# A buffer of their own for the transposed probability blocks of odd batches in a cross-attention loop

**Profiler page.** How to read it: one execution, slowest core, us unless ns; L and a number is a source line. 1 busy time by engine, 2 the same in 40 slices (tenths; PEclk the granted TensorE clock), 3 DMA queues, 4 the chain that set the end, 5 groups by cost and what they waited for, 6 DMA issues and landing times.

```text
span 1705.1 us, 37712 instructions
## 1 busy us (share of the span) xinstructions
PE 1610.4 (94%) x15500; PEld 1339.3 (79%) x15500; DVE 1140.9 (67%) x1556; ACT 638.4 (37%) x1593; POOL 225.1 (13%) x300
## 2 busy tenths in 40 slices
PE   5899999999999999887999999999799999999999
PEld 4677777777777777767888898888688888888887
DVE  3666677777777777777677778787685555545533
ACT  2655555555555554446422232322222222222221
POOL 1000000000000000122112121211032022202200
PEclk9999999999999999999999999999999999999999
DMA  6144334333333334554121212112322112112100
GB/s 223 38 112 112 109 105 108 107 107 108 109 107 107 107 109 112 155 187 168 44 70 37 68 43 56 55 49 62 89 56 62 57 30 75 49 44 54 44 31 25
DMA packets 120304, 144.61 MB, mean 85 GB/s; under 512 B 11936, under 2 KB 85792, under 8 KB 118944
## 3 DMA queue, kind: packets, MB, share of 16 engines
q1 hardware_dynamic: 120224, 143.52, 29.3%
HBM read 67.97 MB, written 25.17 MB: 55 GB/s over the span
## 4 chain that ended last, share of the span: by engine, by line
PE 64%; DVE 15%; DMA 8%; SPq 6%; ACT 3%; issue 3%; POOL 0%; DVEq 0%; ACTq 0%
PE project L348 30%; PE project L1329 14%; SPq L621 5%; PE scores L1818 3%; PE scores L1816 3%; PE project L1818 3%; PE project L1816 3%; DMA cross_probs_t<-cross_scores 3%; ACT cross_scores_probs L945 2%; DVE cross_row_max L1071 2%; DMA cross_probs_t<-cross_scores_probs 2%; DVE cross_scores_probs L1088 2%; DVE cross_scores_probs L420 2%; DMA x<-cross_x 2%; PE project L1438 2%
## 5 line engine op out<-in xcount | busy, mean ns | idle before, releaser
L1329 PE MATMUL project<-ff_xt,w_ternary 128*128 128x512 f32 x1024 | 253.1, 389 | 0.0
L1329 PEld LDWEIGHTS project<-ff_xt,w_ternary 128*128 128x128 f32 x1024 | 192.1, 188 | 40.0 <-issue 0.2
L1339 ACT ACTIVATE hidden<-project,b_sb 128x512 f32<-128x512 f32 x128 | 88.2, 689 | 339.5 <-PE project L1329 339.5
L945 ACT ACTIVATE cross_scores_probs<-cross_scores_probs,exp_bias,logit_scale 128x128 f32<-128x128 f32 x256 | 123.0, 482 | 138.3 <-DVE exp_bias L1076 138.3
L348 PE MATMUL project<-self_xt_hi,self_w_hi 128*128 128x256 f32 x512 | 149.3, 292 | 4.9 <-DVE self_xt_lo L543 3.9
L348 PE MATMUL project<-self_xt_lo,self_w_hi 128*128 128x256 f32 x512 | 146.2, 285 | 0.0
L348 PE MATMUL project<-self_xt_hi,self_w_lo 128*128 128x256 f32 x512 | 146.0, 285 | 0.0
L945 ACT ACTIVATE cross_probs<-cross_scores,exp_bias,logit_scale 128x128 f32<-128x128 f32 x256 | 122.9, 483 | 24.3 <-DVE exp_bias L1076 24.3
L348 PE MATMUL project<-ctx_hi,cross_w_hi 128*128 128x512 f32 x256 | 105.6, 412 | 15.4 <-DVE ctx_lo L1101 15.4
L348 PE MATMUL project<-cross_w_hi,ctx_hi 128*128 128x512 f32 x256 | 105.5, 412 | 0.0
L348 PEld LDWEIGHTS project<-self_xt_hi,self_w_hi 128*128 128x128 f32 x512 | 99.6, 194 | 7.4 <-issue 5.4
(11 more groups left out here) (172 smaller groups left out, 3988.0 us busy)
## 6 DMA issues: line engine op xcount, KB each, us to landing
ctx_raw<-in_ctx SPq DMA_DIRECT2D x64, 256.0 KB, 3.9
cross_probs_t<-cross_scores_probs SPq DMA_DIRECT2D x128, 128.0 KB, 2.6
cross_probs_t<-cross_scores SPq DMA_DIRECT2D x128, 128.0 KB, 2.9
cross_xt_raw<-in_x_t SPq DMA_DIRECT2D x64, 128.0 KB, 2.5
cross_x<-in_x SPq DMA_DIRECT2D x32, 256.0 KB, 2.8
x<-cross_x SPq DMA_DIRECT2D x32, 256.0 KB, 2.7
self_x<-x SPq DMA_DIRECT2D x32, 256.0 KB, 2.8
self_x_norm<-self_blocks_t SPq DMA_DIRECT2D x64, 128.0 KB, 2.7
```

The costliest lines, as they stand in the source:

```text
L945: last = nc.scalar.activation(c_p[buf][:, cols], c_s[buf][:, cols], ACT.Exp, bias=exp_bias[:, buf, g:g + 1], scale=logit_scale[:, parity(u ...
L1329: last = nc.tensor.matmul(PJ[m % 2][:], w1_q[:, c, cols], x_t[parity(v)][:, c].rearrange("p n a r -> p (n a r)"), start=(c == 0 and x_t is ...
L1339: nc.scalar.activation(h_raw[:, m % 2, :], PJ[m % 2][:], ACT.Relu, bias=b1_sb[:, m:m + 1]).then_inc(h_relu, 1)
```

**Timings so far.**

| what | before |
|---|---|
| time, median of 3 runs | 1709.46 us (1706.53 to 1710.1) |
| the profiled execution: its time, its span | 1706.86 us, 1705.1 us |
| PE busy (TensorE matmul) | 1610.4 us, 94% |
| DVE busy (VectorE) | 1140.9 us, 67% |
| ACT busy (ScalarE) | 638.4 us, 37% |
| granted TensorE clock, mean | 0.989 of full speed |
| shares of the chain that ended last | PE 64%, DVE 15%, DMA 8%, SPq 6% |

**Computes.**

```python
def xattn(Q, K, V, mask, W_Q, W_K, W_V, W_O):     # 16 heads of 32
    q, k, v = split(Q @ W_Q.T), split(K @ W_K.T), split(V @ W_V.T)
    e = einsum('bhqd,bhkd->bhqk', q, k) / sqrt(32)
    w = softmax(where(mask, -inf, e), axis=-1)
    return merge(einsum('bhqk,bhkd->bhqd', w, v)) @ W_O.T
# x: (64, 64, 512), ctx: (64, 512, 512), all float32
x = x + xattn(layernorm(x), ctx, ctx, mask, ...)
x = x + self_attention(layernorm(x), ...)          # top-k of 64 among 64 keys, with biases
x = x + ternary_ffn(layernorm(x), W1, b1, W2, b2)  # 512 -> 2048 -> 512, relu
```

**Modification.** The blocks of odd batches are written to a region of SBUF that the self attention uses only later (`self_q_t`, its second half), and the gather reads them there. The wait for the gather of batch q - 2 moves, for odd batches, from the mask addition to the transpose. Even batches stay as they are, and so does the order of steps on every engine.

```diff
+        c_blocks = [c_s[0], sq_t[:, 1].rearrange("p c b s -> p (c b s)")]
...
             def probs_gather(u, q):
...
                 for a in range(4):
                     e.dma_start(c_pt[q % 2][:, 256 * a:256 * a + 256],
-                                c_s[q % 2][32 * a:32 * a + 32, :]).then_inc(C.pt_in[q % 2], 16)
+                                c_blocks[q % 2][32 * a:32 * a + 32, :]).then_inc(C.pt_in[q % 2], 16)
...
             def maxima(u, q):
...
-                wait(e, C.pt_in[q % 2], total(u, 128, 64 * (q // 2)))
+                if q % 2 == 0:
+                    wait(e, C.pt_in[0], total(u, 128, 64 * (q // 2)))
...
             def probs_blocks(u, q):
                 wait(e, C.p_norm, total(u, 4, q + 1))
+                if q % 2:
+                    wait(e, C.pt_in[1], total(u, 128, 64 * (q // 2)))
                 nc.vector.transpose(
-                    c_s[q % 2].rearrange("p (j i r) -> p i j r", j=4, r=32),
+                    c_blocks[q % 2].rearrange("p (j i r) -> p i j r", j=4, r=32),
                     c_p[q % 2].rearrange("p (i j k) -> p i j k", j=4, k=32)).then_inc(C.p_t, 1)
```

**After the run.** Run time went down by 1.5%.

The changed kernel takes 1680.32 us (median of four runs, 1678.48 to 1684.07) against 1707.99 us (1701.63 to 1710.1, four runs) of the kernel before. The ratio is 0.9847, 95% interval 0.9814 to 0.988: 26 us less, give or take 6 us. The profiled execution took 1678.48 us with a span of 1676.7 us, 28.4 us less than before.

A forecast was written before the change was run, and what follows sets the result against it. The prediction took TensorE to bound the cross loop. Two of its waits, 16 us and 8 us over 15 units, should vanish: 1709.5 - 24 = 1685.5 us, predicted as 1686 us, between 1681 and 1695, with chance 0.94 for faster.

The forecast's parts named there:

- TensorE bounds the loop; only its own late starts count: Cross loop, 60 to 730 us: TensorE works nearly without a break; VectorE matters only where its late results hold TensorE up.
- of the 46.4 us VectorE wait most is off the path: Mask addition of batch 3, idle about 3.1 us in 15 units: most of the 46.4 us does not set the end.
- 1.6 us in each of 15 units, 24 us: Two TensorE delays, batch 2's product and first output projection, should both vanish: 16 us and 8 us over 15 units.
- 0.51 us before the output projection: TensorE's wait for the attended values' low part, 0.36 + 0.15 us in each of 15 units: 8 us gained.
- 1.09 us before the product of batch 2: TensorE's wait for batch 2's gather, 0.94 + 0.15 us in each of 15 units: 16 us gained.
- The mark-up of 0.15 us on a listed idle: TensorE matmuls: an interruption costs some 0.15 us beyond its listed idle, as matmuls listed with 0.39 us start 0.23 apart.
- The 3.06 us gained exceed the 1.6 us needed: VectorE from batch 3's mask addition to batch 2's transpose and gather comes up to 3 us earlier, covering both TensorE delays.
- The waits for the odd gathers stay, 8.7 us: TensorE's waits, taken as for batch 1's gather, stay at 8.7 us; the change doesn't advance that gather's issue or transpose.
- The strongest way to the other side: VectorE's mask addition and reduction slow batch 1's gather by 2 us in 15 units, 30 us: about 1716 us; slower, chance 0.02.
- The moved wait costs nothing: Wait moved from mask addition to transpose: it should be long over when the transpose comes; no size given.

**Why the prediction was right, and where its numbers were off.**

The main cause of the gain, 26 us by the ratio of the times and 28.4 us between the two profiled executions: in each of 15 units of four batches, VectorE's mask addition of batch 3 stood about 3.1 us for the gather of batch 1, because it wrote to the buffer that the gather was reading. That pushed the transpose and gather of batch 2 past the point where TensorE wanted them. TensorE started the product of batch 2 with the values (here: batch 2's product) 10.60 us after that of batch 1 before, and 8.97 us after it now. With the new buffer kept and only this wait put back, the kernel took 1709.58 us, a ratio of 0.9999 (0.9987 to 1.0012) to the old one: all of the gain hangs on this one wait.

- **TensorE bounds the loop; only its own late starts count.** The prediction held that of the 46.4 us VectorE wait most is off the path. It was so: a wait of 46.4 us went and the time fell by 26 to 28 us. The Trainium skill says the same of such cases in "Perfetto Trace Analysis", section "Optimization Strategies": when the matmul engine idles for other engines, the engines that block the critical path are the ones to work on. The trace agrees: VectorE's busy time is unchanged (1140.9 and 1142.9 us), and TensorE's waits for the even gather fell from 15.1 to 0.5 us.
- **1.6 us in each of 15 units, 24 us.** The forecast gain was made of 0.51 us before the output projection and 1.09 us before the product of batch 2. Measured on exactly this stretch, from the product of batch 1 to that of batch 2: 10.60 to 8.97 us in the median unit, 25.2 us in 15. The mark-up of 0.15 us on a listed idle, from the 0.23 us between starts of matmuls listed with 0.39 us, is what made this fit; the listed idles alone (15.1 + 5.4 us) gave 20.5 us.
- **The 3.06 us gained exceed the 1.6 us needed.** Right, with less to spare than the difference of 1.4 us suggests: counted from TensorE's scores of batch 3, in the unit read, the blocks of batch 2 are there 0.93 us before TensorE can want them. One VectorE reduction of 1.13 us put ahead of the mask addition of the changed kernel uses this slack up. It gave 1685.44 us (ratio 0.9852, against 0.9847 for the change), nothing that can be told from zero, and left the distance between the two products at 8.97 us; the 0.2 us beyond the slack are covered by batch 1's product, which itself starts 0.5 us late on average. Two reductions gave 1696.83 us (0.991) and a distance of 9.64 us.
- **The waits for the odd gathers stay, 8.7 us.** TensorE's waits for batch 1's gather stayed in kind, at 6.2 us, and the stretch that holds them, from the scores of batch 3 to batch 1's product, shrank by 2.2 us. Batch 1's product starts up to 1.2 us late after the change and 0.3 to 1.7 us before, differently from unit to unit, so this may be scatter: with the old wait put back they were 9.8 us, with one VectorE reduction added to the changed kernel 8.1 us.
- **What lies between the forecast 24 us and the traced 28.4 us.** The prediction counted fifteen units and nothing else. The sixteenth and last unit was 1.9 us shorter in the trace, 0.4 us came from ahead of the loop, and behind the loop 1.6 us were given back. With the 1.2 us by which 25.2 exceeds 24, the 2.2 us of the odd gathers and 0.3 us elsewhere, these terms make the 4.4 us. The share of the last unit and that behind the loop are not shown to come from the change. The last unit took 51.6 us before and 49.7 us after, but 50.8 us with the old wait put back, and 50.7 to 51.6 us in the other kernels tried. From the last product to the end it took 945.0 us before and 946.7 us after, but 947.1 us with the old wait put back and 943.8 us in the kernel with the gather issued ahead of the store.
- **The time itself.** The measured median of 1680.32 us lies 6 us below the forecast of 1686 us and 0.7 us below the lower end of its range, 1681 us. The kernel before had a median of 1709.46 us when the forecast was made and 1707.99 us with one more run; by the ratio of 0.9847 the change comes to 1683 us from the former, inside the range. The interval of that ratio is 6 us wide on either side, so the median alone does not show that the forecast gain was too small.
- **The strongest way to the other side, batch 1's gather slowed by 2 us by VectorE's work beside it.** It did not happen: from the scores of batch 3 to the product that needs that gather it took 4.47 us before and 4.50 us after in the median unit, and less in the sum.
- **The moved wait costs nothing.** VectorE now waits for the previous odd gather only ahead of the transpose of an odd batch. These transposes show no idle time before them.

That the buffer as such does nothing, neither good nor bad, is shown from both sides. With the old shared buffer and all old waits, but with the sync queue issuing batch 1's gather ahead of the previous unit's store, the kernel took 1676.55 us (ratio 0.9801, 0.9784 to 0.9817), as fast as the change or slightly faster. In the kernel before, the gather had been held back: the queue first waited for the store to land so that it could load the next x, 30.4 us over the loop in the kernel before, and the gather, ready at about 291.8 us in the unit read, was issued at 293.86 us. The Trainium skill states in "DMA: Bandwidth & Descriptors", section "Anatomy of one DMA — SWDGE (gpsimd) path", that DMA engines do not wait on semaphores and that any such wait is made by the issuing sequencer. The trace agrees for the sync queue: in the unit read, one wait in it delayed a gather that did not depend on it by 2 us. Whether both edits together give more than either was not tried.

**What to carry to other kernels.**

When a buffer is written again while a DMA still reads it, look at who is late behind the writer, not at how long the writer waits: 46.4 us of waiting were worth 25 us, because the engine that bounds the loop was late by 1.6 us in a unit and no more. Before giving memory to a second buffer, look at why the first is held so long; here two lines swapped in the DMA queue freed it early enough. Count the lateness of successive waits from one fixed point: if an earlier wait moves the engine, it has already paid part of the later one, and a delay below the slack costs nothing.

**What the runs showed of the hardware.**

- The instruction behind a VectorE reduction of 128x1024 listed with 1.21 us started 1.13 us after it (290.43 to 291.56 us), and back-to-back matmuls of 512 columns listed with 0.39 us start 0.23 us apart: the durations overlap, so prices are better read from start to start.
- A gather of batch 2, four DMAs of 128 KB each from SBUF to SBUF, needed about 4.55 us from its first issue until the waiting product began, of which about 1.9 us passed until the fourth was issued (each listed with 0.60 us) and about 2.6 us until that one landed. The issue by one queue is a large part of the latency.
- Taking 1.6 us of idle time from TensorE in each unit left the granted clock in the cross loop at 1.00 (100 to 680 us). In the first 100 us behind the loop it was 0.95 before and 0.91 after, but also 0.91 in the kernel with the old wait and the old time, and 0.95 in the fast one with the gather issued first. So it does not follow the gain; what sets it stays open.
